# Recurrence, expert layer and second attention's operands as one program over four chunks, with table matmuls at both attentions' heads

## What was changed

The five stages become one program, stage_middle, over four chunks in the order 0, 2, 1, 3 (the recurrence's halves). Every engine runs one list that goes from the recurrence's features to the attention's operands; the norms are those of the flow (their roots on POOL), and the first 512-column products of the experts, up_base, stand ahead of their routing. The experts' weights are loaded once, at this program's start, and serve the ending too. The recurrence's tables lie in the memory of the attention's stacks, so the stacks' fixed rows are loaded after it; its features have four PSUM banks, where there were six. Second, keep_busy issues matmuls of constant tables whose result is not used: 18 behind each attention's operands, and 3 behind each side unit that stands before the first scores. Deleted code (stage_operands, stage_project, stage_recurrence, stage_lora_route, stage_lora) is left out here.

```diff
+BUSY_LOADS = 18
+def keep_busy(core, pe, bank, times):
+
+
+    for _ in range(times):
+        pe.matmul(bank, field(core.masks, MASKS, "ident"), core.masks[:, 0:CW], start=True, stop=True)
 
...
                 turn(c)
+            keep_busy(core, pe, proj_ps[:, 0, 0:2, :], BUSY_LOADS)
...
+BUSY_SIDE = 3
...
             pe.wait_ge(fixed.sem, fixed.at(16 * stacks.fixed))
-            for item in PE_ORDER:
+            first_score = min(n for n, item in enumerate(PE_ORDER) if item[0] == "score")
+            for n, item in enumerate(PE_ORDER):
                 if item[0] == "score":
                     score(*item[1:])
                 elif item[0] == "turn":
@@ -1408,6 +1300,8 @@
...
                 else:
                     side(item)
+                    if n < first_score:
+                        keep_busy(core, pe, score_slot(n), BUSY_SIDE)
...
+SLOTS = (0, 2, 1, 3)
...
+class Recurrence:
...
+    BANKS = 4
...
+class PlainOperands:
...
+    def project(self, pe, c):
+        if c >= 2:
+            pe.wait_ge(self.rest_ready.sem, self.rest_ready.at(2 * (c - 1)))
+            pe.wait_ge(self.high_ready.sem, self.high_ready.at(2 * (c - 1)))
+            pe.wait_ge(self.v_ready.sem, self.v_ready.at(c - 1))
+        for i, name in enumerate("qk"):
+            last = pe.matmul(self.bank(c, i), field(self.weights, W_ALI, name), self.xT[:, c * CW:(c + 1) * CW],
+                             start=True, stop=True)
+        last.then_inc(self.turned.sem, 1)
+        for j in range(CHUNK):
+            t = CHUNK * c + j
+            last = pe.matmul(self.v_bank(c)[:, j * P:(j + 1) * P], self.xT[:, t * P:(t + 1) * P],
+                             field(self.weights, W_ALI, "v"), start=True, stop=True)
+        last.then_inc(self.vps_ready.sem, 1)
...
+    def copies(self, act, c):
+        act.wait_ge(self.turned.sem, self.turned.at(c + 1))
+        if c >= 2:
+            act.wait_ge(self.stored[c % 2].sem, self.stored[c % 2].at(16 * (c // 2)))
+        for i in range(2):
+            act.mul(self.parts[:, c % 2, self.place(i, 0), :], self.bank(c, i),
+                    self.scale if i == 0 else 1.0).then_inc(self.high_ready.sem, 1)
+        for i in range(2):
+            act.wait_ge(self.rest_ready.sem, self.rest_ready.at(2 * c + i + 1))
+            act.copy(self.parts[:, c % 2, self.place(i, 1), :], self.rest[:, i, :]).then_inc(self.middle_ready.sem, 1)
+        act.wait_ge(self.vps_ready.sem, self.vps_ready.at(c + 1))
+        if c == 0:
+            act.wait_ge(self.ones_set.sem, self.ones_set.at(1))
+        b, t0 = divmod(CHUNK * c, SEQ_TILES)
+        v_of = self.v_tok[:, b * HEADS:(b + 1) * HEADS, t0:t0 + CHUNK, 0:DH].rearrange("p h j d -> p j h d")
+        act.copy(v_of, self.v_bank(c).rearrange("p (j g d) -> p j g d", j=CHUNK, d=DH)).then_inc(self.v_ready.sem, 1)
...
+    def store(self, sp, c):
+        if c == CHUNKS // BATCH:
+            for s in self.stored:
+                sp.wait_ge(s.sem, s.at(16))
+            load_stacks(self.core, sp, 0, self.stacks)
+        sp.wait_ge(self.high_ready.sem, self.high_ready.at(2 * c + 2))
+        sp.wait_ge(self.low_ready.sem, self.low_ready.at(2 * c + 2))
+        sp.dma_start(self.stacks.parts[:, :, c * CW:(c + 1) * CW].rearrange("a p n -> p a n"),
+                     self.parts[:, c % 2, :, :]).then_inc(self.stored[c % 2].sem, 16)
...
+def stage_middle(core, shared, rec, first, lora, second, operands, loads, loaded, fixed_rows):
+    nc = core.nc
+    F, ALL = lora.F, lora.ALL
+    LAST = CHUNKS - 1
+    with nc.Block() as block:
+        @block.tensor
+        def _(pe):
+            rec.features_pe(pe)
+            rec.sums_pe(pe, 0)
+            rec.out_pe(pe, 0)
+            rec.sums_pe(pe, 1)
+            rec.out_pe(pe, 1)
+            for c in (0, 1):
+                first.turn(pe, c)
+            pe.wait_ge(*loaded)
+            lora.logits(pe, 0)
+            rec.wait_features(pe)
+            for n in range(F):
+                lora.up_base(pe, n)
+            for c in (0, 1):
+                lora.low(pe, c)
+            first.turn(pe, 2)
+            lora.turn_picks(pe, 0)
+            rec.wait_ring(pe)
+            for i in range(2):
+                lora.choose(pe, 0, i)
+            first.turn(pe, 3)
+            lora.up_first(pe, 0)
+            lora.up_first(pe, 1)
+            lora.up_second(pe, 0)
+            for n in range(ALL):
+                c, m = divmod(n, F)
+                if c != 1 and m in (0, 2) and c + 1 < CHUNKS:
+                    lora.choose(pe, c + 1, m // 2)
+                if n + 2 < ALL:
+                    lora.up_first(pe, n + 2)
+                if n + 1 < ALL:
+                    lora.up_second(pe, n + 1)
+                if n == 5:
+                    for i in range(2):
+                        lora.choose(pe, 2, i)
+                lora.down(pe, n)
+                if n == 0:
+                    lora.logits(pe, 1)
+                if n in (1, 2):
+                    lora.low(pe, n + 1)
+                if n == 3:
+                    lora.turn_picks(pe, 1)
+                if c and m == 3:
+                    second.turn(pe, c - 1)
+            for c in range(CHUNKS):
+                if c < 2:
+                    pe.wait_ge(lora.second_relu.sem, lora.second_relu.at(ALL - 2 + 2 * c))
+                    pe.wait_ge(lora.side_used.sem, lora.side_used.at(2 + 2 * CHUNKS))
+                if c == 2:
+                    second.turn(pe, LAST)
+                second.wait_xT(pe, SLOTS.index(c))
+                operands.project(pe, c)
+            pe.wait_ge(lora.out_ready.sem, lora.out_ready.at(ALL))
+            lora.wait_added(pe, LAST)
+            keep_busy(core, pe, shared.banks[:, 4, :], BUSY_LOADS)
+        @block.scalar
+        def _(act):
+            rec.features_act(act)
+            for c in (0, 1):
+                first.copy(act, c)
+            act.wait_ge(*loaded)
+            lora.exp(act, 0)
+            for c in (0, 1):
+                lora.copy_low(act, c)
+            first.copy(act, 2)
+            lora.copy_picks(act, 0)
+            first.copy(act, 3)
+            lora.relu_first(act, 0)
+            lora.relu_first(act, 1)
+            lora.relu_second(act, 0)
+            for n in range(ALL):
+                c, m = divmod(n, F)
+                if n + 2 < ALL:
+                    lora.relu_first(act, n + 2)
+                if n + 1 < ALL:
+                    lora.relu_second(act, n + 1)
+                if n in (1, 2):
+                    lora.copy_low(act, n + 1)
+                if n == 1:
+                    lora.exp(act, 1)
+                if n == 3:
+                    lora.copy_picks(act, 1)
+                if c and m == 3:
+                    second.copy(act, c - 1)
+            for c in range(CHUNKS):
+                if c == 2:
+                    second.copy(act, LAST)
+                operands.copies(act, c)
+        @block.vector
+        def _(dve):
+            rec.keys_dve(dve)
+            for h in range(HALVES):
+                rec.products_dve(dve, h)
+            rec.times_dve(dve, 0)
+            for b in range(BATCH):
+                rec.add_dve(dve, 0, b)
+                first.stats(dve, b)
+            rec.times_dve(dve, 1)
+            for c in (0, 1):
+                first.scale(dve, c)
+            for b in range(BATCH):
+                rec.add_dve(dve, 1, b)
+                first.stats(dve, 2 + b)
+            dve.wait_ge(*loaded)
+            lora.route_scores(dve, 0)
+            first.scale(dve, 2)
+            lora.route_picks(dve, 0)
+            first.scale(dve, 3)
+            for i in range(2):
+                lora.multiply(dve, 0, i)
+            for n in range(ALL):
+                c, m = divmod(n, F)
+                lora.sum_of(dve, n)
+                if m == 0 and c:
+                    lora.add(dve, c - 1)
+                if c != 1 and m in (0, 2) and c + 1 < CHUNKS:
+                    lora.multiply(dve, c + 1, m // 2)
+                if n == 1:
+                    lora.route_scores(dve, 1)
+                if n == 2:
+                    lora.route_picks(dve, 1)
+                if n == 5:
+                    for i in range(2):
+                        lora.multiply(dve, 2, i)
+                if c and m == 1:
+                    lora.wait_added(dve, c - 1)
+                    second.stats(dve, c - 1)
+                if c and m == 2:
+                    second.scale(dve, c - 1)
+            lora.add(dve, LAST)
+            lora.wait_added(dve, LAST)
+            second.stats(dve, LAST)
+            operands.rest_of(dve, 0)
+            second.scale(dve, LAST)
+            for c in range(1, CHUNKS):
+                operands.rest_of(dve, c)
+        @block.gpsimd
+        def _(pool):
+            operands.set_ones(pool)
+            lora.spread_picks(pool)
+            for h in range(HALVES):
+                rec.last_product_pool(pool, h)
+            for c in range(CHUNKS):
```

(141 more changed lines are left out.)

644 lines of the change are left out of this document (137 added, 507 removed).

## The program it belongs to

```python
# step 5: gated linear recurrence over pairs of features
V, Q, Fg = jnp.split(x @ W_in, 3, axis=-1)
V, Q, Fg = gelu(V), gelu(Q), sigmoid(Fg)
lam = lb + (1.0 - lb) * Fg;  K = 1.0 - lam
S = lam_t[..., :, None] * S + k_t[..., :, None] * v_t[..., None, :]   # scanned over axis 0, of length 2
o_t = jnp.einsum('bhk,bhkv->bhv', q_t, S)                             # x += o @ W_out
# step 6: 8 experts that share wi, wo and differ by a rank-16 term; top 2
scores = softmax(layernorm(x) @ gate_w.T + gate_b);  top_v, top_i = top_k(scores, 2)
inter = x @ wi.T + bi + (x @ lora_A[e].T) @ lora_B[e].T
out += gate * (relu(inter) @ wo.T + bo)
# step 7: causal attention, 16 heads of 8, linear bias per head
att = q k^T / sqrt(8) + slope * (key - query);  y = softmax(att) v;  x += y @ w_proj.T
# step 8: the experts of step 6 again
```

## The kernel as it stood

| what | us |
|---|---|
| median of 3 runs (lowest, highest) | 1078.58 (1078.35, 1079.63) |
| the profiled execution, its own time | 1078.2 |
| its span in the trace | 1075.6 |
| PE busy | 932.8 (87%) |
| DVE busy | 702.4 (65%) |
| ACT busy | 588.1 (55%) |
| mean granted PE clock | 0.91 |

### Profiler output for the unedited kernel

The page is one execution under the profiler, slowest core; times in us unless marked ns, Lnnn a source line. Parts: engine busy times, 40 slices in busy tenths (PEclk is TensorE's granted clock), DMA queues, the critical chain, the costliest instruction groups (busy, mean ns, idle before and its releaser), DMA issues. The chain is left out here.

```text
span 1075.6 us, 18208 instructions
## 1 busy us (share of the span) xinstructions
PE 932.8 (87%) x6700; PEld 471.8 (44%) x6700; DVE 702.4 (65%) x1537; ACT 588.1 (55%) x1121; POOL 203.0 (19%) x441
## 2 busy tenths in 40 slices
PE   3427999999989999789999769975799999998898
PEld 2212333333337775456777344543333333333454
DVE  4968999998425656567564563453889999841542
ACT  1233678878766664224776423334367777884332
POOL 0550233222210022301000100003022322211100
PEclk9755899999999999899999889987579999998999
DMA  4041112100011000000000010015211210000000
GB/s 102 31 130 48 32 56 95 32 4 2 1 64 46 1 2 1 1 1 1 1 2 1 1 35 1 0 25 162 59 32 53 75 32 3 3 2 1 1 21 20
DMA packets 22430, 31.59 MB, mean 29 GB/s; under 512 B 5808, under 2 KB 14384, under 8 KB 22064
## 3 DMA queue, kind: packets, MB, share of 16 engines
q1 hardware_dynamic: 22344, 30.46, 9.7%
HBM read 22.71 MB, written 7.34 MB: 28 GB/s over the span
## 5 line engine op out<-in xcount | busy, mean ns | idle before, releaser
L1506 ACT ACTIVATE probs<-score_ps 128x512 f32<-128x512 f32 (+2 forms) x640 | 312.4, 570 | 87.1 <-PE score_ps L1360 84.6
L1433 DVE TENSOR_REDUCE negmax<-side_ps 128x2 f32<-128x1024 f32 (+3 forms) x256 | 286.1, 1169 | 27.8 <-PE side_ps L1325 27.1
L1360 PE MATMUL score_ps<-q_stack,k_stack 54*128 54x512 bf16 (+3 forms) x768 | 167.6, 347 | 5.9 <-ACT probs L1506 3.2
L1383 PE MATMUL sums_ps<-probs,v_tok 128*9 128x512 f32 (+3 forms) x1536 | 162.7, 502 | 1.2 <-ACT sums L1496 1.0
L1325 PE MATMUL side_ps<-k_stack,q_stack 54*128 54x512 bf16 (+3 forms) x768 | 138.2, 368 | 8.4 <-DVE negmax L1433 7.6
L2584 DVE SCALAR_TENSOR_TENSOR x<-banks,share,x 128x128 f32<-128x128 f32 x256 | 71.9, 344 | 75.7 <-PE banks L2535 74.9
L2535 PEld LDWEIGHTS banks<-w_moe,square 128*128 128x128 f32 x768 | 100.6, 192 | 46.9 <-issue 41.7
L1544 POOL TENSOR_SCALAR_AFFINE_SELECT probs<-probs 128x512 f32<-128x512 f32 (+1 forms) x120 | 77.7, 665 | 150.9 <-ACT probs L1506 142.7
L2535 PE MATMUL banks<-w_moe,square 128*128 128x128 f32 x768 | 101.6, 275 | 0.8 <-DVE x L2584 0.4
L2520 PE MATMUL banks<-xT_first,w_moe 128*128 128x512 f32 x192 | 100.5, 609 | 0.0
L1360 PEld LDWEIGHTS score_ps<-q_stack,k_stack 54*128 54x128 bf16 x768 | 54.1, 96 | 91.6 <-ACT probs L1506 69.3
(11 more groups left out here) (309 smaller groups left out, 1271.4 us busy)
## 6 DMA issues: line engine op xcount, KB each, us to landing
parts_rot<-parts SPq DMA_DIRECT2D x4, 768.0 KB, 3.7
q_stack<-rows SPq DMA_DIRECT2D x192, 2.0 KB
parts_ali<-parts SPq DMA_DIRECT2D x4, 768.0 KB, 4.2
w_pair<-w_pair SPq DMA_DIRECT2D x1, 2561.0 KB, 8.9
w_moe<-w_moe SPq DMA_DIRECT2D x1, 1540.0 KB, 7.8
q_stack<-parts_rot SPq DMA_DIRECT2D x16, 96.0 KB
k_stack<-parts_rot SPq DMA_DIRECT2D x16, 96.0 KB
q_stack<-parts_ali SPq DMA_DIRECT2D x16, 96.0 KB
```

The source lines that it names most:

```text
L1360: last = pe.matmul(score_slot(m)[:, at:at + b - a], k_stack[own(s), first + kt * P:first + (kt + 1) * P], q_stack[own(s), first + a:first ...
L1383: last = pe.matmul(sums_ps[j * SLOT:j * SLOT + DH + 1, a - half * CW:b - half * CW], v_tok[:, g * GROUP + j, kt, :], probs[:, (g * N + i) ...
L1433: last = dve.tensor_reduce(negmax[:, :, pair, first:first + step * (len(segments) - 1) + 1:step], bank[:, :, 0:len(segments) * n_keys * P] ...
L1506: act.activation(probs[:, u % PROBS_RING, j, 0:w], score_slot(m)[:, 0:w], ACT.Exp).then_inc(exp_done.sem, 1)
```

## A guess before measuring

Between the flow and the second attention no engine was taken to set the pace, except PE in the expert loop. Savings of 10 + 14 - 2 + 8 = 30 from 1078.6 gave about 1048 us, range 1031 to 1063.

## On the chip

New time over old: 0.9863, so faster.

| what | before | with the change |
|---|---|---|
| median of 4 runs (lowest, highest), us | 1078.46 (1077.80, 1079.63) | 1063.88 (1062.45, 1065.24) |
| ratio to before, 95% interval | | 0.9863 (0.9845 to 0.9882) |
| span of the profiled execution, us | 1075.6 | 1061.0 |
| PE busy, us | 932.8 | 953.0 |
| mean granted PE clock | 0.91 | 0.946 |

The kernel is 14.6 us faster; 30 were forecast. The two traces, cut at the same events, say where the 14.6 us of span come from. "Features" is the first product of the recurrence, "loop" runs from the first product with chosen rows to the experts' last product, "maxima" from the first reduction, "scores" from the first score product.

What follows compares the result with a forecast made beforehand.

Steps and rivals of the forecast that it cites:

- A warm clock at the heads: At both attentions' heads: an earlier warm PE clock saves 5 us each, 4 net of added PE work, 8 together.
- The 1 us per head for the added work: At each attention's head: PE time of the added table matmuls, 1 us taken off the 5 us expected from the clock.
- Behind the loop: From the expert loop's end to the second attention's first maxima: 36 us falls to an estimated 22, saving about 14.
- Ahead of the loop: Before the expert loop: norm and routing run under the recurrence's second half, up_base fills PE's wait; 10 of 24 us saved.
- The loop, 2 us of added work: In the expert loop, at PE's pace: the added second norm and logits cost perhaps 2 us.
- The rival that was named: Heads' clock stays 0.50, some 18 units each 0.8 us longer, 29 together; middle saves only 20: 1088 us; slower: chance 0.06.

## Afterwards

### Why the prediction missed: the heads gave nothing

The kernel got 14.6 us faster, 1078.46 to 1063.88, and within the spread of the runs all of that comes from the merge of five stages into one program: with the table matmuls (matmuls of constant tables, issued only to keep TensorE's clock up) taken out and the merge kept, it took 1061.99 us, where the change took 1064.85 and the kernel before 1077.02 on the same chip; the intervals of the first two overlap. The forecast had 30 us in four terms. In what follows the loop is the experts' products; at the head of each attention, the maxima are the stretch from the first reduction on VectorE to the first score product, and the scores the one from there to the first weighing (the product of the weights with v).

- **A warm clock at the heads, 8 us forecast, nothing measured. This is the step that failed.** It took 5 us per attention for the clock, less 1 us for the added TensorE (PE) time. It compared a window at half clock, in which VectorE (DVE) was busy 5.33 us of 8, with a later one at full clock, in which DVE was busy 7.64, and took the difference for the clock's; both windows lie in the scores and behind them, not in the maxima, where the table matmuls stand. The maxima go at DVE's pace at half clock already. In the first attention they take 20.30 us at a granted 0.50 with DVE busy 19.57 (table matmuls out), and 21.90 us at 1.00 with DVE busy 20.99 (with them); from the first reduction to the step that combines the first maxima it is 10.7 us and 10.9. The scores that follow lost the clock again in a few microseconds and were 0.7 and 2.0 us shorter than before, 0.7 and 0.8 shorter than with the table matmuls taken out. From first maxima to first weighing each attention is 0.9 us longer than before.
- **The 1 us per head for the added work was too little as well.** It took a unit's products from a row without mask products, 0.61 us. In the first attention, at full clock, the last five units before the scores, each with its three table matmuls, take PE 1.08 to 1.26 us, about as long as the 1.14 us of a reduction, so PE has nothing to spare and the first scores come 1.6 us later. In the second they come 2.9 us later, 1.6 of it in the first units, which run at half clock (below).
- **By an estimate it would have been little even with the clock held there.** With one more table matmul ahead of each score, the first attention's scores ran at 1.00 throughout and took 18.9 us instead of 15.4; less the 4.5 us of those 21 matmuls, that leaves about 14.4, so some 1 us to be had. In the second attention the clock fell all the same, and the kernel as a whole was at 1077.11 us, as before the change.
- **Behind the loop, 14 us forecast, 10.6 measured.** The mechanism is right: with the second norm of the first three chunks put behind the loop again, the way to the first maxima is 35.3 us instead of 23.8, and the time 1077.04. The size was off by a little: 22 us forecast against 23.6 for what remains, and the loop's end was put at 713 where its last product starts at 715.4.
- **Ahead of the loop, 10 us forecast, 8.7 measured** (5.7 in a second trace of the change, at a lower granted clock). The mechanism is right, and both named parts carry it: with the first norm's statistics taken behind the recurrence the stretch from the recurrence's first product to the loop is 52.5 us instead of 42.6 to 45.6, and the time 1073.56; with up_base (the experts' first products) behind the routing it is 48.3, and the time 1070.55. The kernel before took 1078.65 on the chip of these two.
- **The loop, 2 us of added work forecast, 3.8 measured.** It runs at PE's pace (65.20 us busy of 65.80), and 5.1 us of products moved into it (the experts' rank-16 terms, the routing's logits, the second norm's transposes), less the 2.8 of up_base that moved out; the rest is smaller groups.

The three parts of the merge that were undone one at a time gave back some 12, 9 and 6 us, more together than the whole gain. In each of these runs the granted clock of the stretch fell too (to 0.78 behind the loop, to 0.76 ahead of it), so such prices do not add up.

The shortfall is 15.4 us: 8.8 at the heads (8 forecast, and the two attentions from first maxima to last score 0.6 and 0.2 us longer), 1.8 in the loop, 4.7 on the two ways to and from it, and 1.3 in the ending, which ran the same instructions at a clock of 0.93 against 0.96; the start and the flow gave back 1.2. The range ended at 1063, and was drawn around a sum that held the 8 us.

The rival that was named (the clock stays at 0.50 at the heads, 0.8 us more per unit, 1088 us) did not come true either: the clock was up over the maxima. But its price shows at the second attention's first units, whose reductions start 1.94 and 1.93 us apart, against 1.14 before. This is PE's timeline with the change at the second head (start, us, engine, line, operation, count, [idle before <-releaser]):

```profile
723.80 4.05 PE L146 MATMUL banks<-masks 128*128 128x512 bf16 x18
732.72 0.26 PE L1213 MATMUL side_ps<-masks 64*128 64x128 bf16 x2 [4.87 <-DMA k_stack<-parts_ali]
...
733.42 1.46 PE L146 MATMUL score_ps<-masks 128*128 128x512 bf16 x3
```

The 18 table matmuls end 4.87 us before the stacks arrive; by then the clock is down, and the first unit's three take 1.46 us (0.82 later, at full clock). The 18 themselves, at full clock, start (4.05 - 0.38) / 17 = 0.216 us apart (0.38 us is the last one's own duration). The Trainium skill, "TensorE: Matmul & The Clock Gate", section "Wait — 56ns, not 53.3ns?", states 215.7 ns between starts for 512 columns when warm; the trace agrees.

### What to carry to other kernels

Before a slow clock is priced, ask in each stretch which engine is busy throughout at that clock: a stretch in which VectorE is busy 19.6 of 20.3 us gained nothing from a faster TensorE here, and the matmuls added to TensorE's list put what stands behind them off by 1.6 and 2.9 us. What paid here was to let the norm and the routing of the next layer's first chunks begin while the last chunks of the layer before still run, on both sides of a loop that TensorE fills. What is moved into such a loop is paid for there: it grew by 3.8 us, against 19.3 us saved on the two ways to it and from it.

### What the hardware showed

TensorE lost its clock while it was hardly idle. With the change, at the second attention's scores (windows of 2 us, columns as above):

```profile
758.00:760.00 2.00, 1.90 (x19) 0.94 (x17) 2.00 (x2) 2.00 (x6) 0.44 (x3) 1.00 0.03 8
760.00:762.00 2.00, 1.76 (x10) 0.50 (x8) 1.61 (x3) 2.00 (x5) 0.00 (x0) 0.86 0.00 0
762.00:764.00 2.00, 2.00 (x13) 0.76 (x10) 1.03 (x1) 1.88 (x4) 0.00 (x0) 0.50 0.01 2
```

And in the windows of 8 us from 768, with weighings from 774:

```profile
768.00:776.00 8.00, 7.90 (x43) 2.30 (x41) 5.76 (x8) 5.76 (x12) 3.19 (x8) 0.50 0.24 68
776.00:784.00 8.00, 7.98 (x106) 3.50 (x102) 6.96 (x8) 5.78 (x13) 1.86 (x3) 0.84 0.02 4
```

PE was busy 1.90 and 1.76 of 2 us when the clock fell from 1.00 to 0.50, stayed there with 7.90 of 8 busy, and was granted more only after the weighings had begun. What it did before the fall were products of the q and k stacks, of 54 rows, and of mask halves, of 64; the table matmuls, at which the clock had been 1.00, and the weighings have 128. Which of these differences counts is not shown: with the same products alone the clock was still 1.00 from 758 to 760 us. With one more table matmul ahead of each score it held at 1.00 through the first attention's scores, and in the second it fell to 0.56 at 775 to 778 us, behind a window of 3 us in which PE was busy for 1.87.

Second, how long the same instructions take differs from trace to trace, and with it the clock: from the first attention's last weighing to the recurrence it took 281.9 us at 0.98 in the run without table matmuls and 287.1 at 0.96 with the change, and the loop 69.2 us at 0.95 and 65.8 at 1.00. Such differences, 5.2 and 3.4 us, are about as large as the 4 us that the table matmuls were to bring at each attention.
